# Transposed adjacency tiles loaded by converting DMAs from GpSimd into TensorE's tensor, without staging or copies

## The chip, the cores and the metric

One Trainium2 chip, all 8 NeuronCores, each with its own TensorE (PE), VectorE (DVE), ScalarE (ACT), GpSimd (POOL) and SyncE (SP). The metric is the device time of the slowest core in microseconds. The work is divided by graph: 16 graphs, two per core, no traffic between cores. Every core runs the same program on its own two graphs, called slot 0 and slot 1.

## The reference, cut to what matters

Four graph layers, each followed by a residual and a layer norm. x is 16 x 1024 x 256, adj is 16 x 1024 x 1024 with entries 0 or 1 in float32.

```python
# layers 0 and 2
norm = (sum(abs(adj), -1) + 1e-6) ** -0.5          # layer 2 without abs
f_hom = (adj @ ((x @ theta) * norm)) * norm
gate  = sigmoid(x @ W_t + b_t)
x = layernorm(x + elu(gate * f_hom + (1 - gate) * (x @ W_h)))
# layer 1: curr = x @ W.T; three times curr = (adj / row_sum) @ curr; out = sum of conv_w[k] * curr + b; leaky
# layer 3: out = adj @ (x @ weight) + bias
```

So each graph needs six products with its adjacency (one in layer 0, three in layer 1, one each in layers 2 and 3), and all of them use the same 4 MiB matrix, which stays in SBUF once it is loaded.

## The kernel before, in words

The program of a core is eight steps in the order layer 0 slot 0, layer 0 slot 1, layer 1 slot 0 and so on (`ORDER`). A step first puts x through the weights, 8 tiles of 128 nodes (`through_weights`, L462 and L476), then makes the product with the adjacency (`product`, L524). Each float32 operand of the dense side is split into a high part of float32r and a remainder (`f_hi` by ACT at L677 and L738, `f_lo` by DVE at L832), so that two passes of TensorE give float32 accuracy. The adjacency has to stand in SBUF as float32r: `adj[s]`, [128, 8 tiles, 1024], the weights operand of every product.

The adjacency comes in twice. `adj_rows` (rows on partitions) is needed for the degrees: ACT sums the absolute values of a row tile (`degrees`, L583), DVE collects bits that float32r could not hold (`mask`, L778 and L784). After the eighth row tile of a slot ACT adds up those marks (`mark`, L597), PE sums over partitions (L427) and DVE makes a flag of it (L791, L795); where it is zero, as with these inputs, the ordinary branch runs. `adj_t` (transposed) is what TensorE multiplies with.

Both pass through a ring of five stages of 512 KB, `stage_adj`, by DMAs that SP issues (L367) in the order of `PASSED` (L320): 8 row tiles of slot 0, 8 transposed tiles of slot 0, 8 row tiles of slot 1, 8 transposed tiles of slot 1. From the sixth on SP waits before each issue until the tile five places earlier has been used (`stage_free`, L356). Between them it issues the two halves of x of slot 1 and the weights of layer 1 (`second_weight`), after the 16th, 18th and 20th tile. A transposed tile is used by copying it, with rounding to float32r, from its stage into `adj[s]`. The tables `COPIES` and `ACT_COPIES` place these copies: in slot 0 DVE makes all 8 (one each in the turn of x tile 5, 6 and 7 and five after the last), in slot 1 DVE makes 6 (one each in the turn of x tile 3 to 6 and two after the last) and ACT two after the last. The DVE copy is L767, ACT's is L591.

TensorE waits for a copy in `product`: the blocks run over (m, t), the adjacency tile m and the output tile t; for the first two steps t = 0, 1, 2 are begun together (`BEGUN_TOGETHER`), so tile m is asked for after 3 x m blocks of two matmuls. Then t = 3 to 7 follow, each over all m, and after each the PE transposes a pair of x tiles of the next step (L419, `turn`).

POOL computes norms (`find_norms`, L999 and L1002), the gates (L1018), mixes gate and product (`mix`, L1025 and L1028) and finds the inverse deviation of the layer norm (`inverse_deviation`, L1035 to L1041). Each engine runs its list in written order, so whatever stands ahead in the list delays all behind it. DVE's residual and statistics of a step (`residual`, L898 and L902, L916, L921) wait for `mix` and for ACT's exponential (`exponential`, L643, L645).

## Time and profile before

| | |
|---|---|
| median of 3 runs | 341.4 us (340.65 to 342.46) |
| the profiled execution's own time | 340.34 us |
| its span, slowest core | 338.2 us |
| PE, DVE, ACT, POOL busy | 303.7, 231.2, 155.3, 149.4 us |
| DMA moved | 23.93 MB, all but 0.47 MB on one queue |

The own time is what the same clock as the runs' gave for that execution; the span goes from the first to the last instruction of the slowest core and is 2.1 us shorter. The profile's second part cuts the span into 40 slices of 8.5 us: a digit 9 is an engine busy for nine tenths or more. The DMA is busy in the first ten slices only, which is where both forms of both adjacencies come in; after that the program is nearly without DMA until the results are stored.

### The profile page before, as it was taken

Reading aid. Unit: us, or ns where it says so; the run is one execution under the profiler, and the core shown is the slowest. Engines: PE = TensorE matmul, PEld = TensorE weight load, DVE = VectorE, ACT = ScalarE, POOL = GpSimd, SP = SyncE. Lnnn points to the kernel's source line nnn. Section 1 sums busy time; section 2 is a strip of 40 time slices with the busy share of each in tenths; the row PEclk is TensorE's granted clock in tenths of the full one; section 3 lists DMA queues with packets and bytes.
Section 4 is the critical chain, followed back from the end, with each engine's and each line's share of the span. In section 5 each row is a group of like instructions: output and inputs, shape, how many; then the busy total and the mean of one; then the engine's idle time right before and its main releaser. Section 6 shows DMA issues by size and latency. Waiting matters only on the chain.

```text
span 338.2 us, 6088 instructions; the slowest of 8 cores (333.0 to 338.2 us)
## 1 busy us (share of the span) xinstructions
PE 303.7 (90%) x2244; PEld 287.4 (85%) x2244; DVE 231.2 (68%) x483; ACT 155.3 (46%) x337; POOL 149.4 (44%) x236
## 2 busy tenths in 40 slices
PE   2787898879895999999999999999999999799992
PEld 1676797757885999999999999989998999799991
DVE  0679479887899777438874445784598649977452
ACT  2678136686475344202533211375266626533622
POOL 0115057783587840001881000533656365984732
PEclk9999879999999799999999999999999999999998
DMA  6987996347500000000000000000000000000131
GB/s 189 309 292 195 278 323 236 123 145 245 210 0 2 2 0 2 0 2 2 1 2 0 2 0 2 0 4 0 2 0 3 0 2 0 1 2 2 43 144 68
DMA packets 6947, 23.93 MB, mean 71 GB/s; under 512 B 768, under 2 KB 1152, under 8 KB 6656
## 3 DMA queue, kind: packets, MB, share of 16 engines
q1 hardware_dynamic: 6912, 23.47, 21.8%
q8 instruction: 22, 0.36, 0.4%
q14 instruction: 13, 0.11, 0.1%
HBM read 21.37 MB, written 2.10 MB: 69 GB/s over the span
## 4 chain that ended last, share of the span: by engine, by line
PE 49%; DVE 23%; DMA 9%; POOL 7%; issue 5%; ACT 4%; SPq 1%; DVEq 0%; POOLq 0%; ACTq 0%
PE product_ps L524 36%; PE x_ps L462 5%; DMA stage_adj<-in_adj_t 5%; DVE y L902 5%; DMA stage_adj<-in_adj_rows 4%; DVE y L898 3%; DVE abs_adj L778 3%; PE product_ps L462 2%; DVE f_lo L832 2%; PE turn_ps L419 2%; PE product_ps L476 2%; POOL mixed L1028 2%; DVE xt_lo L817 2%; PE logit_ps L476 2%; DVE stats L916 1%
## 5 line engine op out<-in xcount | busy, mean ns | idle before, releaser
L524 PE MATMUL product_ps<-f_hi,adj 128*128 128x256 f32 x768 | 191.4, 289 | 5.0 <-DVE adj L767 2.3
L524 PE MATMUL product_ps<-f_lo,adj 128*128 128x256 f32 x768 | 187.8, 284 | 0.0
L524 PEld LDWEIGHTS product_ps<-f_hi,adj 128*128 128x128 f32 x768 | 148.7, 194 | 7.0 <-issue 4.5
L524 PEld LDWEIGHTS product_ps<-f_lo,adj 128*128 128x128 f32 x768 | 148.8, 194 | 0.0
L1035 POOL TENSOR_SCALAR rstd<-mean_var 128x2 f32<-128x2 f32 x32 | 8.8, 276 | 119.0 <-DVE mean_var L921 118.5
L652 ACT ACTIVATE x<-y,shift,rstd 128x256 f32<-128x256 f32 x63 | 34.2, 594 | 27.7 <-POOL shift L1041 27.7
L572 ACT ACTIVATE xt_hi<-turn_ps 128x512 fp32r<-128x512 f32 x32 | 18.9, 596 | 59.0 <-PE turn_ps L419 59.0
L832 DVE SCALAR_TENSOR_TENSOR f_lo<-product_ps,norms,f_hi 128x256 fp32r<-128x256 f32 x40 | 19.2, 479 | 27.4 <-ACT f_hi L738 25.7
L462 PE MATMUL x_ps<-w_hi,xt_hi 128*128 128x512 f32 (+1 forms) x80 | 29.6, 370 | 4.0 <-DVE w_lo L927 1.9
L817 DVE TENSOR_TENSOR xt_lo<-turn_ps,xt_hi 128x512 fp32r<-128x512 f32 x32 | 21.8, 684 | 13.7 <-ACT xt_hi L572 13.7
L738 ACT ACTIVATE f_hi<-product_ps,norms 128x256 fp32r<-128x256 f32 x32 | 14.5, 471 | 35.7 <-PE product_ps L524 35.7
L846 DVE SCALAR_TENSOR_TENSOR side<-product_ps,norms,side 128x256 f32<-128x256 f32 x48 | 22.6, 474 | 9.7 <-PE product_ps L524 9.7
L462 PE MATMUL x_ps<-w_lo,xt_hi 128*128 128x512 f32 (+1 forms) x80 | 29.2, 364 | 0.0
L462 PE MATMUL x_ps<-w_hi,xt_lo 128*128 128x512 f32 (+1 forms) x80 | 28.8, 360 | 0.0
L1025 POOL TENSOR_TENSOR mixed<-mixed,gate 128x512 f32<-128x512 f32 x16 | 21.1, 1318 | 15.4 <-DVE mixed L873 15.4
L419 PE MATMUL turn_ps<-identity,x 128*128 128x128 f32 x128 | 19.8, 283 | 8.2 <-DMA x<-in_x 6.7
L1028 POOL TENSOR_TENSOR mixed<-mixed,side 128x512 f32<-128x512 f32 x16 | 24.8, 1549 | 1.3
L1039 POOL TENSOR_TENSOR rstd<-rstd,minus_half 128x2 f32<-128x2 f32 x32 | 23.1, 723 | 2.7
L873 DVE SCALAR_TENSOR_TENSOR mixed<-product_ps,norms,side 128x256 f32<-128x256 f32 x32 | 14.7, 473 | 12.5 <-PE product_ps L524 12.3
L583 ACT ACTIVATE f_hi<-stage_adj 128x1024 fp32r<-128x1024 f32 x16 | 17.0, 1064 | 12.6 <-DMA stage_adj<-in_adj_rows 12.6
L419 PEld LDWEIGHTS turn_ps<-identity,x 128*128 128x128 f32 x128 | 15.3, 146 | 8.5 <-issue 7.5
L902 DVE SCALAR_TENSOR_TENSOR y<-expo,y 128x512 f32<-128x512 f32 x16 | 21.8, 1363 | 0.5
(93 smaller groups left out, 529.6 us busy)
## 6 DMA issues: line engine op xcount, KB each, us to landing
stage_adj<-in_adj_rows SPq DMA_DIRECT2D x16, 512.0 KB, 9.4
stage_adj<-in_adj_t SPq DMA_DIRECT2D x16, 512.0 KB, 5.4
x<-in_x SPq DMA_DIRECT2D x4, 512.0 KB, 10.6
stage_adj<-in_weights SPq DMA_DIRECT2D x1, 1024.0 KB, 5.1
out<-x SPq DMA_DIRECT2D x1, 1024.0 KB, 4.1
out<-x SPq DMA_DIRECT2D x3, 256.0 KB, 2.5
gate<-in_weights SPq DMA_DIRECT2D x1, 512.0 KB, 6.6
constants<-in_small SPq DMA_DIRECT2D x1, 258.5 KB, 7.7
```

The lines of the kernel that those rows point to most:

```text
L419: last = nc.tensor.transpose(turn_ps[u % 2][:, k, t * P:(t + 1) * P], xs[s][:, 2 * u + t, k * P:(k + 1) * P], identity[:, :])
L462: last = nc.tensor.matmul(x_bank(step, t)[:, 0:width * D], x_part[:, k, tile], w_part[:, k, first:first + width, :], start=n == 0, stop=n ...
L524: last = nc.tensor.matmul(product_bank(step, stage, t), block, f, start=(m == 0 and part is f_hi), stop=(m == T - 1 and part is f_lo))
L572: nc.scalar.activation(xt_hi[:, :, 2 * u * P:(2 * u + 2) * P], turn_ps[u % 2][:, :, :], ACT.Copy).then_inc(act_xt_hi.sem, 1)
L652: last = nc.scalar.activation(xs[step.slot][:, t, :], y_buffer(step, u)[:, t % 2, :], ACT.Identity, scale=rstd[:, t:t + 1], bias=shift[:, ...
L817: nc.vector.tensor_tensor(xt_lo[:, :, at], turn_ps[u % 2][:, :, :], xt_hi[:, :, at].bitcast(F32), ALU.subtract).then_inc(dve_xt.sem, 1)
L832: nc.vector.scalar_tensor_tensor(f_lo[:, b, t, :], source, scale, f_hi[:, b, t, :].bitcast(F32), ALU.mult, ALU.subtract).then_inc(dve_f.se ...
L846: nc.vector.scalar_tensor_tensor(side[:, t, :], source, norms[:, s, CONV + stage + 1, t:t + 1], side[:, t, :], ALU.mult, ALU.add).then_inc ...
L902: nc.vector.scalar_tensor_tensor(to, expo[:, u % 2], -1.0, to, ALU.add, ALU.add).then_inc(dve_y.sem, 1)
L1025: nc.gpsimd.tensor_tensor(mixed[:, u % 2], mixed[:, u % 2], pair(gate, u), ALU.mult).then_inc(pool_mul.sem, 1)
L1028: nc.gpsimd.tensor_tensor(mixed[:, u % 2], mixed[:, u % 2], pair(side, u), ALU.add).then_inc(pool_mix.sem, 1)
L1039: nc.gpsimd.tensor_tensor(at, at, minus_half[:, 0:2], ALU.pow).then_inc(pool_rstd.sem, 1)
```

## The change

SP now passes only the 16 row tiles through the ring. The 16 transposed tiles are loaded by DMAs that POOL issues, from float32 in HBM to float32r in `adj[s]`, each with a semaphore of its own; TensorE waits for that semaphore. All 16 copies by DVE and ACT are gone. The order on SP is now: row tiles of slot 0 (with the second half of x of slot 0 after the second), then after the eighth both halves of x of slot 1 and `second_weight`, then the row tiles of slot 1, each gated by its stage. POOL waits for the second half of x of slot 0, finds the first norms, and then issues its DMAs between its other work of step 0: three before `find_norms` of pair 1, two before that of pair 2, two before that of pair 3, one before the last gates (`LOADS`); then four of slot 1 ahead of `mix` 0, two ahead of `mix` 1 and two ahead of the first inverse deviation (`LATER_LOADS`). The branch for adjacencies that float32r can't hold waits for the loads instead of the copies; it does not run here.

```diff
+LOADS = {0: [(0, 0), (0, 1), (0, 2)], 1: [(0, 3), (0, 4)], 2: [(0, 5), (0, 6)], 3: [(0, 7)]}
+LATER_LOADS = {0: [(1, 0), (1, 1), (1, 2), (1, 3)], 1: [(1, 4), (1, 5)], 2: [(1, 6), (1, 7)]}
-        PASSED = [(s, whole, m) for s in range(SLOTS) for whole in (adj_rows, adj_t) for m in range(T)]
+        PASSED = [(s, m) for s in range(SLOTS) for m in range(T)]
@@ block.sync
-            for n, (s, whole, m) in enumerate(PASSED):
+            for n, (s, m) in enumerate(PASSED):
                 if n >= STAGES:
                     stage_free(*PASSED[n - STAGES])
-                sp.dma_start(stage_adj[:, n % STAGES, :], whole[s, m]).then_inc(staged[n % STAGES], 16)
-                if n == 2 * T - 1:
-                    load_half_x(1, 0)
-                if n == 2 * T + 1:
-                    load_half_x(1, 1)
-                if n == 2 * T + 3:
-                    sp.dma_start(second_weight, weights[:, FIRST]).then_inc(load_second, 16)
+                sp.dma_start(stage_adj[:, n % STAGES, :], adj_rows[s, m]).then_inc(staged[n % STAGES], 16)
                 if n == 1:
                     load_half_x(0, 1)
+                if n == T - 1:
+                    load_half_x(1, 0)
+                    load_half_x(1, 1)
+                    sp.dma_start(second_weight, weights[:, FIRST]).then_inc(load_second, 16)
@@ product, block.tensor
-                            pe.wait_ge(*copied(step.slot, m))
+                            pe.wait_ge(adj_loaded[step.slot][m], 16)
@@ block.scalar
-                    for m in ACT_COPIES[step.slot]:
-                        copy_tile(step, m)
@@ block.vector
-                        for m in COPIES[step.slot].get(t, []):
-                            copy_tile(step, m)
...
-                if step.layer == 0:
-                    for m in COPIES[step.slot][T]:
-                        copy_tile(step, m)
@@ block.gpsimd
+            def load_adj(s, m):
+                pool.dma_start(adj[s][:, m, :], adj_t[s, m]).then_inc(adj_loaded[s][m], 16)
...
             pool.wait_ge(half_set, 1)
+            pool.wait_ge(load_x[0][1], 16)
+            pool.sem_inc(waits_apart, 1)
...
                 for u in range(PAIRS):
+                    if step.place == 0:
+                        for tile in LOADS[u]:
+                            load_adj(*tile)
...
+                if step.place == 0:
+                    for tile in LATER_LOADS[0]:
+                        load_adj(*tile)
                 if step.gated:
                     mix(step, 0)
+                if step.place == 0:
+                    for tile in LATER_LOADS[1]:
+                        load_adj(*tile)
...
                     mix(step, 1)
+                if step.place == 0:
+                    for tile in LATER_LOADS[2]:
+                        load_adj(*tile)
                 inverse_deviation(step, 0)
```

## Rows read from the trace of the kernel before

**Rows 1.** The page: busy time, DMA and clock in 40 slices, queues.
```profile
PE 303.7 (90%) x2244; PEld 287.4 (85%) x2244; DVE 231.2 (68%) x483; ACT 155.3 (46%) x337; POOL 149.4 (44%) x236
GB/s 189 309 292 195 278 323 236 123 145 245 210 0 2 2 0 2 0 2 2 1 2 0 2 0 2 0 4 0 2 0 3 0 2 0 1 2 2 43 144 68
q1 hardware_dynamic: 6912, 23.47, 21.8%
```
**Rows 2.** The chain that ended last: start, length, what; first 90 us.
```profile
5.85 14.01 DMA stage_adj<-in_adj_rows
...
32.80 9.39 DMA stage_adj<-in_adj_t
42.21 0.70 DVE adj L767
43.05 5.02 PE product_ps L524 x28
...
78.78 8.01 DMA stage_adj<-in_adj_t
86.82 1.07 ACT adj L591
```
**Rows 3.** Timeline of PE: start, length, instruction, idle time before it.
```profile
17.06 1.03 PE L419 MATMUL turn_ps<-identity,x 128*128 128x128 f32 x8
32.10 0.19 PE L427 MATMUL turn_ps<-marks,ones 128*1 128x1 f32 x2 [1.82 <-ACT abs_adj L597]
35.95 0.30 PE L524 MATMUL product_ps<-f_hi,adj 128*128 128x256 f32 x1
...
43.05 0.55 PE L524 MATMUL product_ps<-f_hi,adj 128*128 128x256 f32 x1 [2.31 <-DVE adj L767]
43.40 0.41 PE L524 MATMUL product_ps<-f_lo,adj 128*128 128x256 f32 x1
43.62 0.41 PE L524 MATMUL product_ps<-f_hi,adj 128*128 128x256 f32 x1
47.20 0.28 PE L524 MATMUL product_ps<-f_hi,adj 128*128 128x256 f32 x1
47.31 0.28 PE L524 MATMUL product_ps<-f_lo,adj 128*128 128x256 f32 x1
...
75.15 0.39 PE L476 MATMUL product_ps<-w_hi,xt_hi 128*128 128x256 f32 x1 [0.83 <-DVE gate L825]
77.69 0.39 PE L476 MATMUL logit_ps<-w_hi,xt_hi 128*128 128x256 f32 x1 [0.17 <-DVE gate L825]
86.76 0.35 PE L524 MATMUL product_ps<-f_hi,adj 128*128 128x256 f32 x1 [0.50 <-ACT adj L591]
88.03 0.35 PE L524 MATMUL product_ps<-f_hi,adj 128*128 128x256 f32 x1 [0.32 <-ACT adj L591]
```
**Rows 4.** Stretches: length, engines' busy time, PE clock, DMA share, GB/s.
```profile
9.00:16.00 7.00, 5.48 (x17) 4.65 (x18) 4.86 (x8) 4.37 (x9) 0.95 (x2) 1.00 0.99 304
16.00:20.00 4.00, 4.00 (x29) 3.66 (x28) 1.83 (x3) 1.45 (x4) 0.00 (x0) 1.00 0.91 323
26.00:36.00 10.00, 8.18 (x39) 6.75 (x39) 8.25 (x15) 7.95 (x21) 4.46 (x6) 0.83 0.79 210
42.00:50.00 8.00, 6.95 (x46) 6.96 (x47) 5.54 (x9) 2.56 (x5) 3.79 (x3) 0.79 1.01 326
```
**Rows 5.** Timeline of SP: issue of the eighth transposed tile of slot 0.
```profile
34.34 0.33 SPq L367 DMA_DIRECT2D stage_adj<-in_adj_t  x1
```
**Rows 6.** Timeline of DVE: the last copy of slot 0, and x tile 3 of slot 1.
```profile
43.49 0.69 DVE L767 CAST adj<-stage_adj 128x1024 fp32r<-128x1024 f32 x1 [0.58 <-DMA stage_adj<-in_adj_t]
73.66 1.11 DVE L767 CAST adj<-stage_adj 128x1024 fp32r<-128x1024 f32 x1
```
**Rows 7.** Timeline of POOL, 14 to 72 us.
```profile
33.09 0.62 POOL L1018 TENSOR_SCALAR gate<-gate 128x512 f32<-128x512 f32 x1 [1.12 <-ACT gate L638]
46.13 1.30 POOL L1025 TENSOR_TENSOR mixed<-mixed,gate 128x512 f32<-128x512 f32 x1 [8.07 <-DVE mixed L873]
54.01 0.99 POOL L1035 TENSOR_SCALAR rstd<-mean_var 128x2 f32<-128x2 f32 x1 [1.92 <-DVE mean_var L921]
61.29 1.00 POOL L1035 TENSOR_SCALAR rstd<-mean_var 128x2 f32<-128x2 f32 x1 [1.93 <-DVE mean_var L921]
66.94 2.15 POOL L1028 TENSOR_TENSOR mixed<-mixed,side 128x512 f32<-128x512 f32 x1
71.02 1.28 POOL L1101 TENSOR_TENSOR w_lo<-y,w_hi 128x512 fp32r<-128x512 f32 x1
87.67 0.22 POOL L1035 TENSOR_SCALAR rstd<-mean_var 128x2 f32<-128x2 f32 x1 [4.86 <-DVE mean_var L921]
```

More of the change, by code:

```diff
@@ L211, in gnn_stack @@
         reload_pass = [sem(f"reload_pass{s}") for s in range(SLOTS)]
+        adj_loaded = [[sem(f"adj_loaded{s}_{m}") for m in range(T)] for s in range(SLOTS)]
         reload_adj = [sem(f"reload_adj{s}") for s in range(SLOTS)]
@@ L274, in gnn_stack @@
         pool_shift = signal("pool_shift", every(PAIRS))
-        by_dve = [sum(tiles.values(), []) for tiles in COPIES]
-        dve_copied = [sem(f"dve_copied{s}") for s in range(SLOTS)]
-        act_copied = [sem(f"act_copied{s}") for s in range(SLOTS)]
-        def copied(s, m):
-            if m in ACT_COPIES[s]:
-                return act_copied[s], ACT_COPIES[s].index(m) + 1
-            return dve_copied[s], by_dve[s].index(m) + 1
         def f_buffer(step, stage):
@@ L317, in looked_at, with stage_of @@
             return [(STEPS[s], m) for s in range(SLOTS) for m in LOOKS[s].get((step.place, in_products, t), [])]
-        PASSED = [(s, whole, m) for s in range(SLOTS) for whole in (adj_rows, adj_t) for m in range(T)]
-        def stage_of(s, whole, m):
-            n = PASSED.index((s, whole, m))
+        PASSED = [(s, m) for s in range(SLOTS) for m in range(T)]
+        def stage_of(s, m):
+            n = PASSED.index((s, m))
             return n % STAGES, n // STAGES + 1
@@ L353, in _, with stage_free @@
             sp.dma_start(constants[:, 0:D], small[:, 0:D]).then_inc(load_bias, 16)
-            def stage_free(s, whole, m):
-                if whole is adj_rows:
-                    sp.wait_ge(dve_masked.sem, dve_masked.at(STEPS[s], m + 1))
-                    sp.wait_ge(act_degree.sem, act_degree.at(STEPS[s], m + 1))
-                else:
-                    sp.wait_ge(*copied(s, m))
+            def stage_free(s, m):
+                sp.wait_ge(dve_masked.sem, dve_masked.at(STEPS[s], m + 1))
+                sp.wait_ge(act_degree.sem, act_degree.at(STEPS[s], m + 1))
                 sp.sem_inc(waits_apart, 1)
-            for n, (s, whole, m) in enumerate(PASSED):
+            for n, (s, m) in enumerate(PASSED):
                 if n >= STAGES:
                     stage_free(*PASSED[n - STAGES])
-                sp.dma_start(stage_adj[:, n % STAGES, :], whole[s, m]).then_inc(staged[n % STAGES], 16)
-                if n == 2 * T - 1:
-                    load_half_x(1, 0)
-                if n == 2 * T + 1:
-                    load_half_x(1, 1)
-                if n == 2 * T + 3:
-                    sp.dma_start(second_weight, weights[:, FIRST]).then_inc(load_second, 16)
+                sp.dma_start(stage_adj[:, n % STAGES, :], adj_rows[s, m]).then_inc(staged[n % STAGES], 16)
                 if n == 1:
                     load_half_x(0, 1)
+                if n == T - 1:
+                    load_half_x(1, 0)
+                    load_half_x(1, 1)
+                    sp.dma_start(second_weight, weights[:, FIRST]).then_inc(load_second, 16)
             sp.dma_start(constants[:, D:], small[:, D:]).then_inc(load_small, 16)
@@ L576, in degrees @@
             def degrees(step, m):
-                r, count = stage_of(step.slot, adj_rows, m)
+                r, count = stage_of(step.slot, m)
                 act.wait_ge(staged[r], 16 * count)
@@ L584, in degrees @@
                                      accum_out=sums[:, step.slot, 0, m:m + 1]).then_inc(act_degree.sem, 1)
-            def copy_tile(step, m):
-                r, count = stage_of(step.slot, adj_t, m)
-                act.wait_ge(staged[r], 16 * count)
-                nc.scalar.activation(adj[step.slot][:, m, :], stage_adj[:, r, :],
-                                     ACT.Copy).then_inc(act_copied[step.slot], 1)
             def mark(step):
@@ L615, in end_sums @@
                     for m in range(T):
+                        act.wait_ge(adj_loaded[s][m], 16)
+                        act.sem_inc(waits_apart, 1)
                         act.dma_start(abs_adj[:, :], adj_t[s, m]).then_inc(reload_pass[s], 16)
@@ L761, in _ @@
         def _(dve):
-            def copy_tile(step, m):
-                r, count = stage_of(step.slot, adj_t, m)
-                dve.wait_ge(staged[r], 16 * count)
-                nc.vector.tensor_copy(adj[step.slot][:, m, :], stage_adj[:, r, :]).then_inc(dve_copied[step.slot], 1)
             def mask(step, m):
-                r, count = stage_of(step.slot, adj_rows, m)
+                r, count = stage_of(step.slot, m)
                 dve.wait_ge(staged[r], 16 * count)
```

5 lines of the change are left out of this document (removed).

## The prediction

> **What bounds the kernel now.** I began with the page: PE is busy for 303.7 of 338.2 us and the DMA moves data only in the first 90 us [rows 1]. After that no load of the change exists, so the question is what the first 90 us gain or lose; from there PE is the bound, and a shift reaches the end undiminished. Next the chain that ended last, for that stretch: it runs through the row tiles up to 19.9 us, through the transposed tiles of slot 0 at 32.8 to 42.2 us with a DVE copy behind, and through those of slot 1 at 78.8 to 86.8 us with an ACT copy behind [rows 2]. Then PE's timeline for what it lost there: 2.31 us ahead of adjacency tile 6 of slot 0, and 0.50 and 0.32 us ahead of tiles 6 and 7 of slot 1; 0.83 us in x tile 3 of slot 1 on a DVE result [rows 3]. The stall in slot 0 also costs clock: behind it matmuls start 0.22 us apart (43.40, 43.62), where at 47.20 and 47.31 it is 0.12 at most, so the clock was at its lower level, 1.2 instead of 2.4 GHz, and the granted clock of 42 to 50 us is 0.79 [rows 3, 4]. The lower level lasts some 3 us, so about 1.3 us more: 3.6 us together. Last the stretches for the DMA: where requests are queued it moves 304 to 326 GB/s at a busy share near 1, at 26 to 36 us only 210 at 0.79, since SP waits for stages [rows 4]. So slot 0's product hangs on the DMA's rate and order more than on the copies.
>
> **The change part by part.**
>
> *Slot 0, arrival of the transposed tiles.* Ahead of the last of them (landed at 43.49 us, when its copy began [rows 6]) stand x of slot 0, 1024 KB; weights and bias, 896; 8 row tiles and 8 transposed tiles of 512: 10,112 KB or 10.35 MB. With the change SP no longer holds back what slot 1 needs: behind row tile 7 it issues at once 1024 KB of x and 256 KB of weights, then five row tiles of slot 1 as stages come free (the times at which transposed tiles 0 to 4 were issued until now), 3840 KB or 3.93 MB in all. Two queues now feed the same DMA engines; the trace has one [rows 1], so the share that the new queue gets is bounded from both sides. By 16 us some 3.7 MB have moved (first slice and a part of the second, [rows 1, 4]). At 325 GB/s the remaining 6.65 MB take 20.5 us, to 36.5; a landing comes later than the plain count of bytes, by some 0.9 MB or 2.7 us (row tile 3 ends at 19.86 us by [rows 2], when 4.95 MB had moved and only 4.06 stood up to it): 39.2 us if slot 1's data yield altogether. If all 3.93 MB go ahead, it is 12.1 us later: 51.3 us. With an equal share, half of them do: 45.3 us. The issue says the same: the eighth tile was issued at 34.34 us and took 9.1 us [rows 5, 6]; POOL comes to it only behind the third gates, which end at 33.71 [rows 7], and behind seven DMAs of its own; at 36 to 37 us plus 9 that is 45 to 46. I take 45.5 instead of 43.5: **+2.0 us**, with the stall and the slow clock as before. Ends: -3.6 (no stall, full clock) to +7.8.
>
> The Trainium skill (DMA: Bandwidth & Descriptors, Queues, rings and completion order) has each DMA engine take turns between its queues, a packet at a time; by it the sum would be the equal share. No run here shows it yet.
>
> *The start of slot 0.* The new wait for the second half of x can't hold the first norms for long: PE turns it at 17.06 us without idling before [rows 3], and the next row tiles come after it. The three first transposed tiles compete with row tiles 3 to 7, which the chain follows to 19.9 us [rows 2]; I reckon up to 2 us of delay of the product's start, from 35.95 to 38. Six tiles then take PE until 42.3, so this lies within the wait for tiles 6 and 7 and is not added. The copies taken away ahead of the product's start gain nothing: PE waited at 32.10 for ACT's mark (1.82 us, [rows 3]), which no copy precedes, and ran without a gap from there.
>
> *POOL's issues.* No row shows what an issue costs on POOL. Below, SP's takes 0.33 us [rows 5]; above, POOL's longest tile operation, 2.15; nearest, a POOL write of float32r on 128 partitions, 1.28 [rows 7]; I take 1.3. The first eight and the four behind them run in gaps (POOL waits 8.07 us until 46.13 [rows 7]), apart from the delay of the eighth tile above. The four at 46 to 60 us don't: they stand between the mixes and the inverse deviations on which the norms of slot 1, and so `f_hi` and PE at 65 to 72 us, depend. They cost 4 x 1.3 = 5.2 us; POOL's two waits for `mean_var` there, 1.92 and 1.93 us [rows 7], cover 3.85, since DVE's queue sets those times: **+1.3 us**. Ends: 4 x 0.33 is covered, 0; 4 x 2.15 = 8.6, +4.8.
>
> A POOL operation also gets longer when DVE is in the way: the same 128x2 operation takes 0.22 us at 87.67 and 0.99 at 54.01, under a DVE instruction that reads two tensors [rows 7]. DVE is busy for almost all of 50 to 60 us, so an issue may suffer likewise; this is in the upper end. The Trainium skill (SBUF — State Buffer, Who interferes with whom) says that GpSimd writes the descriptors of its DMAs through a port that DVE locks in its two-port modes, which plain fp32 copies enter; by it the 14 DVE copies removed were the worst neighbours, and the issues would stay near its fixed cost (DMA: Bandwidth & Descriptors, Latency and other measured facts: about 1 us to the first byte). By that price the four would be 4.0 us, almost covered, and the sum 1.2 us lower.
>
> *Slot 1.* Its eight tiles would be in place by about 60 us (4.2 MB behind slot 0's at 325 GB/s is 13 us, shared), long before 81. Gone are the waits of 0.50 and 0.32 us in the product; and in the turns of x tiles 3 to 6 the copies: the first takes 1.11 us [rows 6] directly ahead of the result PE waited 0.83 us for, and with it the next small wait of 0.17 at 77.69 [rows 3]: 1.0. Together 1.8; for the slower pace between the two product waits 0.2 more: **-2.0 us**. What is late next is DVE's residual chain at 88 to 105 us, which moves with the product. The residual of slot 0 that stood behind the copies at 84.9 us starts some 2 us earlier, no more than the product. Ends: -1.0 (if the ACT and POOL chain takes the place of the copies in x tile 3) to -3.0 (if the chain behind the residual gains too).
>
> *The sum.* 2.0 + 1.3 - 2.0 = +1.3 us on the profiled execution's own 340.34 us, 341.6. The median of the runs is 1.06 above that execution, so on the median: 341.4 + 1.3 = **342.7 us**.
>
> **The rivals.**
>
> A, the forecast: the transposed tiles of slot 0 share the DMA with slot 1's early data; +1.3 us; own range 340.5 to 345.5. For it: DMA near its highest rate for most of 9 to 42 us.
>
> B, slot 0 comes out even and POOL's issues are covered: an issue at or under 1 us, and a pace at 26 to 36 us that rises from 210 to 320 GB/s (1.1 MB more, 3.4 us of DMA) pays for what slot 1 puts in. Then only the -2.0 of slot 1 stays: 339.4.
>
> C, the other side: the new queue is served first. The tiles land by 40 us, PE's stall in slot 0 goes with its clock loss (-3.6), slot 1 gives -2.0 and half of POOL's +1.3 is covered: about -5, 336.4. Against it: issues on POOL wait for the gates. It decides from the point where the eighth tile lands before 42 us.
>
> D, POOL becomes the bound between 46 and 61 us: an issue takes 2.15 us or is held by DVE; +4.8 there, +2.0 in slot 0, -2.0: 346.2. For it the 0.99 against 0.22 us; it decides above 3.85 / 4 = 0.96 us an issue.
>
> E, the conversion slows the DMA engines: at half the rate 4.2 MB of slot 0 take 26 us instead of 13, minus what overlaps the start of the product some +10: 351. No row has a converting DMA, for or against. That the change doesn't remove what it says is excluded by the code: no copy is left to run.
>
> **How the numbers follow.** A 0.38, B 0.17, C 0.15, D 0.18, E 0.12. Faster or slower by over 0.5% is under 339.7 or over 343.1; a measurement of this kernel can't tell less from no change. A puts 0.20 within and 0.17 above, the rest below; B puts 0.02 within, 0.15 below; C is below; D and E are above. Faster 0.31, same 0.22, slower 0.47. The range is 336.5 to 349.5: it leaves out most of E, and C's lower half.
>
> **What would show it.** A: in the profile of the changed kernel PE idles ahead of an L524 matmul between 40 and 47 us, by a DMA into `adj`, and the product of slot 0 ends later than before; the DMA moves over 300 GB/s through 9 to 45 us. POOL's step: `mix` 1 of step 0 follows `mix` 0 with a gap of 2.6 us, and the inverse deviation no longer waits for DVE. Slot 1's: no wait ahead of L524 at 80 to 90 us, and L825 of x tile 3 ends 1 us sooner after L778. The prediction is wrong if slot 0's stall is gone, if POOL's gap is outside 0.3 to 2.2 us an issue, or if a tile takes over 15 us to land.

## The result and the profile after

| | before | after |
|---|---|---|
| median, lowest and highest of 4 runs each, us | 341.02 (340.31 to 342.46) | 347.16 (346.13 to 347.95) |
| ratio after / before, 95% interval | | 1.0159 [1.009, 1.0228] |
| profiled execution: own time, span of the slowest core | 340.34, 338.2 | 346.40, 344.6 |

The change makes the kernel slower by 6.1 us, 1.6%. (Some executions of the kernels below had the cores of one die at a lower clock and took some per cent longer; the ratios leave these out.) The forecast was +1.3 us; the time lies within the stated range, which is 13 us wide, and outside the forecast's own (340.5 to 345.5).

The page of after, in the same parts as [rows 1]:

```profile
PE 308.7 (90%) x2244; PEld 293.8 (85%) x2244; DVE 222.3 (65%) x469; ACT 153.3 (44%) x335; POOL 157.1 (46%) x252
GB/s 210 315 339 285 340 347 280 175 81 66 57 3 0 3 0 2 0 2 2 0 3 0 2 0 2 1 2 1 2 0 3 0 2 0 0 3 3 30 148 71
q1 hardware_dynamic: 4608, 15.08, 13.6%
q0 software_dynamic: 2304, 8.39, 7.8%
```

The 16 transposed tiles (8.39 MB) have moved to a second queue, DVE lost 14 copies and 8.9 us of work, and PE has 5.0 us more of work on the same 2244 matmuls, so its clock was lower (0.951 in the mean of the span, against 0.982). The DMA does its work earlier: slices 5 and 6 at 340 and 347 GB/s instead of 278 and 323.

The chain that ended last, first 70 us, against [rows 2]: it leaves the row tiles at 27.7 us and hangs on the eighth transposed tile of slot 0, issued at 32.55 and landed 15.10 us later.

```profile
18.52 9.17 DMA stage_adj<-in_adj_rows
...
32.55 15.10 DMA adj<-in_adj_t
47.78 4.87 PE product_ps L509 x22
...
63.52 3.97 issue
67.50 2.90 PE x_ps L447 x6
```

PE's timeline on the same core (0), the matmuls before which it idled, against [rows 3]. Instead of one wait of 2.31 us there are three, 5.61 together; the matmuls between them start 0.21 us apart (41.81, 42.02), where they do at 0.12 with the clock at its upper level.

```profile
41.81 0.41 PE L509 MATMUL product_ps<-f_hi,adj 128*128 128x256 f32 x1 [2.75 <-DMA adj<-in_adj_t]
42.02 0.41 PE L509 MATMUL product_ps<-f_lo,adj 128*128 128x256 f32 x1
...
44.42 0.55 PE L509 MATMUL product_ps<-f_hi,adj 128*128 128x256 f32 x1 [1.13 <-DMA adj<-in_adj_t]
...
47.78 0.55 PE L509 MATMUL product_ps<-f_hi,adj 128*128 128x256 f32 x1 [1.73 <-DMA adj<-in_adj_t]
...
67.50 0.77 PE L447 MATMUL x_ps<-w_hi,xt_hi 128*128 128x512 f32 x1 [3.97 <-issue]
```

The stretches, columns as in [rows 4]. From 42 to 50 us the granted clock is 0.50, the lower of its two levels (1.2 of 2.4 GHz) throughout, where before had 0.79, and PE is busy for 5.13 us instead of 6.95.

```profile
26.00:36.00 10.00, 7.46 (x38) 6.48 (x38) 5.29 (x11) 6.59 (x19) 4.04 (x9) 0.83 1.04 287
42.00:50.00 8.00, 5.13 (x22) 4.59 (x22) 1.42 (x4) 0.00 (x0) 0.42 (x1) 0.50 1.07 347
```

Since one core can mislead (below), here are the landmarks of TensorE, each the median over the eight cores of the time at which a part starts or ends in PE's timeline, in us. The last column is the start of layer 1; the rows of the experiments are read further down.

| kernel | product slot 0 starts | ends | weights slot 1 start | product slot 1 starts | ends | layer 1's product starts |
|---|---|---|---|---|---|---|
| before | 33.7 | 56.2 | 58.4 | 79.4 | 99.2 | 110.2 |
| after | 34.1 | 63.4 | 66.5 | 86.4 | 105.0 | 116.2 |
| e1_hold_slot1 | 33.9 | 63.2 | 67.3 | 86.6 | 105.2 | 115.8 |
| e4_issued_at_once | 35.0 | 63.3 | 66.2 | 86.0 | 104.7 | 115.6 |
| e3_slot1_only | 34.3 | 57.5 | 62.1 | 81.0 | 99.8 | 110.5 |
| e5_slot1_late | 33.5 | 56.0 | 57.8 | 79.4 | 101.8 | 112.2 |
| e6_extra_traffic | 33.0 | 54.8 | 61.5 | 81.3 | 100.6 | 111.4 |
| e7_ordered | 34.1 | 56.0 | 58.2 | 79.9 | 102.2 | 113.0 |
| e9_ordered_placed | 33.5 | 55.7 | 58.2 | 79.7 | 98.2 | 109.1 |
| e10_only_later | 33.9 | 62.5 | 64.6 | 86.5 | 105.1 | 115.6 |
| e8_slot1_placed | 33.6 | 56.3 | 58.5 | 80.3 | 98.8 | 110.0 |
| e11_mark_later | 34.5 | 56.7 | 59.0 | 79.9 | 98.5 | 109.5 |
| e12_marks_later_both | 33.6 | 55.7 | 58.1 | 79.7 | 98.3 | 109.1 |
| e13_last_three | 33.4 | 56.1 | 57.9 | 78.9 | 97.4 | 107.9 |

After against before: +7.2 us at the end of slot 0's product, +8.1 where slot 1's weights start, +7.0 where its product starts, +5.8 where it ends, +6.0 at layer 1; the runs' medians are 6.1 apart. So on the median core the loss is made by the end of slot 0's product, and slot 1 gives back 1.4 from there. The 0.9 between that end and the weights is a longer gap, 3.4 instead of 1.9 us on the median core, and it costs nothing. In before the gap is between 1.5 and 3.3 us on the eight cores, and from the end of slot 0's product to the start of slot 1's it is 23.2 us on every one of them; in after the gap is 2.8 to 3.9 and that stretch 22.8 or 22.9 on seven cores, 23.5 on core 0. Core 0 of before, whose product of slot 0 ends at 56.52, and core 6, where it ends at 53.48:

```profile
58.24 0.47 PE L462 MATMUL x_ps<-w_hi,xt_hi 128*128 128x512 f32 x1 [1.72 <-issue]
...
79.70 0.35 PE L524 MATMUL product_ps<-f_hi,adj 128*128 128x256 f32 x1 [0.64 <-issue]
```
```profile
56.76 0.47 PE L462 MATMUL x_ps<-w_hi,xt_hi 128*128 128x512 f32 x1 [3.28 <-issue]
...
76.67 0.35 PE L524 MATMUL product_ps<-f_hi,adj 128*128 128x256 f32 x1 [0.66 <-issue]
```

**Who used the DMA.** The two queues of after on core 0, from 20 us to the landing of the last transposed tile of slot 0 (packets, MB, share of the 16 engines):

```profile
q0 software_dynamic: 1274, 4.66, 53.3%
q1 hardware_dynamic: 1265, 4.36, 51.3%
```

And the same core's whole DMA up to the last tile's landing, in after up to 47.7 us and in before up to 41.8 us:

```profile
DMA packets 4198, 14.45 MB, mean 303 GB/s; under 512 B 450, under 2 KB 578, under 8 KB 4196
```
```profile
DMA packets 3180, 10.97 MB, mean 262 GB/s; under 512 B 346, under 2 KB 474, under 8 KB 3178
```

The engines served the queues packet by packet in turn, 1274 against 1265 (283 against 283 from 36 to 42 us, 278 against 276 from there to 47.7). 14.45 MB are the 10.35 that the prediction counted up to that tile, 3.6 of the 3.93 of slot 1 that SP had issued, and the first 0.5 of slot 1's own direct tiles. The DMA moved more per us than before (303 against 262 GB/s), and PE waited for the last tile behind 14.45 MB instead of 10.97.

### The profile page after: what moved, and what is told of

It reads as the page before. It is cut to its first block, busy times and chain, and to the rows that moved or that the text cites. A ratio compares the mean times of both kernels' runs of the same rounds, so it can differ in the third digit from the quotient of the medians.

```text
span 344.6 us, 6057 instructions; the slowest of 8 cores (340.5 to 344.6 us)
## 1 busy us (share of the span) xinstructions
PE 308.7 (90%) x2244; PEld 293.8 (85%) x2244; DVE 222.3 (65%) x469; ACT 153.3 (44%) x335; POOL 157.1 (46%) x252
## 3 DMA queue, kind: packets, MB, share of 16 engines
q0 software_dynamic: 2304, 8.39, 7.8%
## 4 chain that ended last, share of the span: by engine, by line
PE 57%; DVE 17%; DMA 10%; issue 5%; POOL 4%; ACT 4%; SPq 1%; DVEq 0%; POOLq 0%
PE product_ps L509 38%; PE x_ps L447 9%; DMA adj<-in_adj_t 4%; DVE y L869 4%; DMA x<-in_x 3%; PE product_ps L447 3%; DMA stage_adj<-in_adj_rows 3%; PE product_ps L461 3%; DVE y L865 3%; PE logit_ps L461 3%; PE turn_ps L404 2%; DVE f_lo L799 1%; DVE stats L883 1%; DVE mixed L840 1%; DVE stats L884 1%
## 5 line engine op out<-in xcount | busy, mean ns | idle before, releaser
L1000 POOL TENSOR_SCALAR rstd<-mean_var 128x2 f32<-128x2 f32 x32 | 8.1, 252 | 114.9 <-DVE mean_var L888 114.5
L557 ACT ACTIVATE xt_hi<-turn_ps 128x512 fp32r<-128x512 f32 x32 | 18.8, 595 | 69.2 <-PE turn_ps L404 69.2
L447 PE MATMUL x_ps<-w_hi,xt_hi 128*128 128x512 f32 (+1 forms) x80 | 31.2, 390 | 6.8 <-issue 4.0
L447 PE MATMUL x_ps<-w_lo,xt_hi 128*128 128x512 f32 (+1 forms) x80 | 30.6, 382 | 0.0
L447 PE MATMUL x_ps<-w_hi,xt_lo 128*128 128x512 f32 (+1 forms) x80 | 30.5, 381 | 0.0
L784 DVE TENSOR_TENSOR xt_lo<-turn_ps,xt_hi 128x512 fp32r<-128x512 f32 x32 | 21.8, 685 | 11.5 <-ACT xt_hi L557 11.5
L404 PE MATMUL turn_ps<-identity,x 128*128 128x128 f32 x128 | 19.8, 282 | 6.5 <-DMA x<-in_x 4.5
L447 PEld LDWEIGHTS x_ps<-w_hi,xt_hi 128*128 128x128 f32 x80 | 17.2, 215 | 8.8 <-issue 7.4
L993 POOL TENSOR_TENSOR mixed<-mixed,side 128x512 f32<-128x512 f32 x16 | 23.9, 1494 | 1.3
```

Of the source, the lines that this page charges most:

```text
L404: last = nc.tensor.transpose(turn_ps[u % 2][:, k, t * P:(t + 1) * P], xs[s][:, 2 * u + t, k * P:(k + 1) * P], identity[:, :])
L447: last = nc.tensor.matmul(x_bank(step, t)[:, 0:width * D], x_part[:, k, tile], w_part[:, k, first:first + width, :], start=n == 0, stop=n ...
L784: nc.vector.tensor_tensor(xt_lo[:, :, at], turn_ps[u % 2][:, :, :], xt_hi[:, :, at].bitcast(F32), ALU.subtract).then_inc(dve_xt.sem, 1)
L993: nc.gpsimd.tensor_tensor(mixed[:, u % 2], mixed[:, u % 2], pair(side, u), ALU.add).then_inc(pool_mix.sem, 1)
```

## The experiments

First theory: slot 0 loses because slot 1's data share the engines with its tiles; undone by issuing them later. Rivals: the issues on POOL come too late (e4), the conversion is slow, the copies' absence changes the other engines' order, and a second loss lies in the gap ahead of slot 1's weights (63.52 to 67.50 above). In the edits shown below, the count `waits_apart` that follows each wait is left out, and three dots stand for further lines.

**e1_hold_slot1.** SP holds slot 1's x, weights and rows back until tiles 4, 6 and 7 of slot 0 have landed.

```diff
                 if n == T - 1:
+                    sp.wait_ge(adj_loaded[0][4], 16)
                     load_half_x(1, 0)
+                    sp.wait_ge(adj_loaded[0][6], 16)
                     load_half_x(1, 1)
+                    sp.wait_ge(adj_loaded[0][7], 16)
                     sp.dma_start(second_weight, weights[:, FIRST]).then_inc(load_second, 16)
```

> The changed kernel, but SP issues the first half of x of slot 1 only when transposed tile 4 of slot 0 has landed, the second half after tile 6, and the weights of layer 1 and the row tiles of slot 1 after tile 7. Theory (the two queues share the DMA engines equally, and slot 1's early data took the half that slot 0's tiles needed): PE's wait for the last transposed tile ends at 40 to 42 us instead of 47 to 48, the product of slot 0 ends about 6 us earlier, and the time is 339 to 342 us. Rival (the converting DMAs or GpSimd's late issues are slow by themselves): the last tile still lands at 46 us or later, and the time stays at 345 to 348 us. A middle case: the row tiles of slot 1 now come late and the degrees of slot 1 are waited for, 342 to 345.

Measured 344.79 us against 339.64, ratio 1.0166 [1.014, 1.0191]: no faster. Yet the waits for slot 0's tiles are gone on three cores, and on the others the last of them ends at 41.5 us or earlier. Core 0, PE's timeline from 30 to 70 us, all idle times over 0.2 us, and two rows of DVE:

```profile
31.31 0.19 PE L418 MATMUL turn_ps<-marks,ones 128*1 128x1 f32 x2 [2.39 <-ACT abs_adj L580]
55.37 1.09 PE L410 MATMUL turn_ps<-identity,x 128*128 128x128 f32 x4 [7.01 <-DVE xt_lo L790]
61.30 0.66 PE L410 MATMUL turn_ps<-identity,x 128*128 128x128 f32 x4 [1.88 <-DVE xt_lo L790]
68.31 0.48 PE L453 MATMUL x_ps<-w_hi,xt_hi 128*128 128x512 f32 x1 [3.21 <-issue]
```
```profile
40.96 1.27 DVE L846 SCALAR_TENSOR_TENSOR mixed<-product_ps,norms,side 128x256 f32<-128x256 f32 x3 [4.75 <-PE product_ps L515]
52.87 0.69 DVE L757 TENSOR_SCALAR abs_adj<-stage_adj 128x1024 int32<-128x1024 int32 x1 [10.65 <-DMA stage_adj<-in_adj_rows]
```

DVE reads the first finished output at 40.96 us, where after does at 48.59 (row at the end): slot 0's tiles came in time. Then DVE stands 10.65 us at slot 1's first row tile, which its list has ahead of the turns that PE needs. SP's order was wrong the other way: the rows were held longest, though DVE asks for them first. The first part of the theory holds; the edit put a new wait in its place.

**e4_issued_at_once.** All eight tiles of slot 0 ahead of `find_norms` 1.

```diff
-LOADS = {0: [(0, 0), (0, 1), (0, 2)], 1: [(0, 3), (0, 4)], 2: [(0, 5), (0, 6)], 3: [(0, 7)]}
+LOADS = {0: [(0, m) for m in range(8)], 1: [], 2: [], 3: []}
```

> The changed kernel, but GpSimd issues all eight transposed tiles of slot 0 at once behind the first norms, instead of 3, 2, 2 and 1 between its other work. Theory (equal share): the tiles land sooner, the eighth at about 40 to 42 us since the new queue is never empty from 20 us on, while the row tiles 4 to 7 of slot 0, which share with them, land later by 2 to 4 us; product of slot 0 starts 1 to 4 us later and is no longer held in its middle; 342 to 345 us. Rival (the order on SP alone matters): no change against the changed kernel, 346 to 348.

Measured 344.01, 344.29, 355.48 and 356.97 us, which gives no ratio. The last wait for a tile of slot 0:

```profile
47.23 0.55 PE L509 MATMUL product_ps<-f_hi,adj 128*128 128x256 f32 x1 [1.43 <-DMA adj<-in_adj_t]
```

47.23 instead of 47.78 on core 0 (47.2 instead of 47.7 on the median core), and slot 0's product ends at 63.3, as in after. So the theory of this run fails: what decides is what stands in the other queue, and not when POOL issues.

**e3_slot1_only.** Slot 0 as in the kernel before, by stages and copies; only slot 1's transposed tiles directly, issued in step 0.

```diff
-        PASSED = [(s, whole, m) for s in range(SLOTS) for whole in (adj_rows, adj_t) for m in range(T)]
+        PASSED = [(s, whole, m) for s, whole in ((0, adj_rows), (0, adj_t), (1, adj_rows)) for m in range(T)]
+LATER_LOADS = {0: [(1, 0), (1, 1), (1, 2)], 1: [(1, 3), (1, 4), (1, 5)], 2: [(1, 6), (1, 7)]}
...
```

> The kernel before for slot 0 (staged and copied); only slot 1's transposed tiles are loaded by converting DMAs from GpSimd, issued when the copies of slot 0 are done: three ahead of the first mix, three ahead of the second, two ahead of the first inverse deviation. Theory (slot 1's part of the change gains 2.0 to 2.4 us and slot 0's part loses everything): 338.5 to 339.5 us where the kernel before takes 341. Rival (the gain of slot 1 is eaten by GpSimd's issues at 46 to 60 us or by contention with slot 1's row tiles): 341 or more.

Measured 340.47 us, ratio 1.0019 [1.0, 1.0038]. Slot 0 ends at 57.5, so six of after's seven us are gone with the direct load of slot 0. Slot 1's product takes 18.8 us instead of 19.8, but that gain is used up. Slot 0 ends 1.3 us later than in before: x and rows of slot 1 now share the DMA with slot 1's transposed tiles, DVE waits for a row tile (2.33 us at 46.41 on core 1), and the last turns in slot 0's product wait for DVE. Core 1, where PE waits longest (before has 0.8 to 2.4 us there):

```profile
56.00 0.66 PE L424 MATMUL turn_ps<-identity,x 128*128 128x128 f32 x4 [3.06 <-DVE xt_lo L824]
```

And slot 1's weights start 4.2 us behind slot 0's end (median of the cores) instead of 1.9.

**e5_slot1_late.** e3 with the same loads issued in step 1, behind the gap.

```diff
-LATER_LOADS = {0: [(1, 0), (1, 1), (1, 2)], 1: [(1, 3), (1, 4), (1, 5)], 2: [(1, 6), (1, 7)]}
+LATE_LOADS = {0: [(1, 0), (1, 1), (1, 2), (1, 3)], 1: [(1, 4), (1, 5)], 2: [(1, 6), (1, 7)]}
```

> As the run before it (slot 0 staged and copied, slot 1's transposed tiles by converting DMAs), but GpSimd issues them in step 1, four ahead of the first gates and two ahead of each of the next two, so that they begin at about 70 us, behind PE's branch out of the first product. Theory (that branch takes 3.1 to 5.0 us instead of 1.5 to 3.3 because PE's next instructions are fetched by the same DMA engines, then full of two queues' data): the gap is back at 2 us, the gain of slot 1, 2.0 to 2.4 us, is kept, and the time is 337 to 338 us where the kernel before takes 339.6. Rival (the longer gap comes from something else, or tiles that late are waited for in the product of slot 1): 339.5 or more.

Measured 342.56 us, ratio 1.0113 [1.0055, 1.017]: slower, as the last tiles now come too late and the product takes 22 us instead of 18.8 in e3. The gap is back at 2.0 us (median). PE's first matmul of slot 1's weights and the stretch of 55 to 59 us (columns as in [rows 4]), first of e3 and then of e5, core 0:

```profile
59.79 0.77 PE L467 MATMUL x_ps<-w_hi,xt_hi 128*128 128x512 f32 x1 [4.59 <-issue]
```
```profile
55.00:59.00 4.00, 0.20 (x2) 0.00 (x0) 3.79 (x8) 2.81 (x5) 2.08 (x2) 0.87 1.01 315
```
```profile
58.13 0.47 PE L467 MATMUL x_ps<-w_hi,xt_hi 128*128 128x512 f32 x1 [2.74 <-issue]
```
```profile
55.00:59.00 4.00, 1.26 (x8) 0.96 (x7) 3.79 (x8) 2.82 (x6) 2.07 (x2) 1.00 0.07 26
```

The other engines do the same in both; the DMA is at a share of 1.01 in the one and 0.07 in the other, and PE, which waits for no semaphore here, begins later under traffic, with its clock lower in the stretch (0.87). So the theory's cause of the gap, the traffic, holds, and its price is not to be seen: from the end of slot 0's product to the start of slot 1's it is 23.9 us on the median core in both, with a gap of 4.2 us and with one of 2.0.

The traces also show what PE stands behind. The profile has queues named "instruction", and one of them, q8, moves packets of 16 KB. In the traces of all 14 kernels, on each of the 112 cores, the last packet of q8 to land ahead of PE's first matmul of slot 1's weights lands 1.1 to 1.8 us before it (median 1.6), whether the gap is 0.7 us or 9.2. On core 0 of e5 that packet starts between 55.6 and 56.6 us and PE at 58.13:

```profile
q8 instruction: 1, 0.02, 5.8%
```

**e6_extra_traffic.** The kernel before, with four more transfers of 512 KB issued by ACT ahead of the gap, from HBM to a part of the result in HBM that is written again at the end; only SP waits for them, before it stores the results.

```diff
+                            if step.place == 0 and t == 5:
+                                for m in range(4):
+                                    part = slice(m % 2 * T // 2, (m % 2 + 1) * T // 2)
+                                    act.dma_start(out[m // 2, :, part, :],
+                                                  adj_t[1, m].rearrange("p (t d) -> p t d", d=D)).then_inc(extra, 16)
```

> The kernel before with four extra transfers of 512 KB from HBM to HBM, issued by ScalarE in output tile 5 of the first product, at about 55 us, which nothing waits for before the end. Theory (instruction fetches of PE's branch stand behind data on the DMA engines): PE's gap ahead of the first L462 of slot 1 grows from 1.5 to 3.3 us by 1 to 2 us on most cores, and the time by 1 to 2 us. Rival (the gap has nothing to do with traffic): the gap stays between 1.5 and 3.3 us.

343.38 and 354.08 us in two executions, so its time says nothing; the gap was 4.7 to 9.2 us on the eight cores. Core 7's first matmul of slot 1's weights, and its stretch of 58 to 62 us:

```profile
62.57 0.76 PE L465 MATMUL x_ps<-w_hi,xt_hi 128*128 128x512 f32 x1 [7.66 <-issue]
```
```profile
58.00:62.00 4.00, 0.00 (x0) 0.00 (x0) 3.08 (x5) 2.87 (x6) 3.61 (x7) 0.54 0.88 184
```

The product of slot 0 ends at 54.91 on this core, no packet of q8 starts from there to 60.0 us, and one starts between 60 and 61:

```profile
q8 instruction: 1, 0.02, 5.7%
```

Plain transfers on another queue do it as well, so it is traffic and not the kind of DMA. The four issues also held ACT for 3 to 5 us, but PE's 1.6 us behind the packet are the same here as elsewhere. A gap of this size does cost: slot 1's product starts 24.4 to 29.0 us behind the end of slot 0's, on the eight cores, instead of 23.2.

**e7_ordered.** All direct, as in after; slot 1's data between slot 0's tiles in the order in which they are used (x halves behind tiles 3 and 6, row tile 0 behind tile 4, the weights behind 7), slot 1's tiles in step 1.

```diff
+                if n == T:
+                    sp.wait_ge(adj_loaded[0][3], 16)
+                    load_half_x(1, 0)
+                    sp.wait_ge(adj_loaded[0][4], 16)
+                if n == T + 1:
+                    sp.wait_ge(adj_loaded[0][6], 16)
+                    load_half_x(1, 1)
+                if n == T + 2:
+                    sp.wait_ge(adj_loaded[0][7], 16)
+                    sp.dma_start(second_weight, weights[:, FIRST]).then_inc(load_second, 16)
...
```

> The changed kernel with the order of the transfers put right: SP issues the first half of x of slot 1 when transposed tile 3 of slot 0 has landed, the first row tile of slot 1 after tile 4, the second half of x and the second row tile after tile 6, the rest after tile 7; GpSimd issues slot 1's transposed tiles in step 1, at about 65 to 75 us. Theory (sharing by order is what the change lost): the product of slot 0 has no wait over 1 us, ends at 53 to 56 us, the branch gap is 2 to 3 us, and with slot 1's 2.0 to 2.4 us the time is 335 to 338 us. Rival (slot 1's first row tile or x comes too late for the middle of the product): a wait of several us ahead of the turns at 42 to 50 us, 339 to 343.

Measured 342.26 us, ratio 1.0081 [1.0056, 1.0106]. Slot 0's product ends at 56.0 us and the gap is 2.0: the loss of after in slot 0 is undone, but the time misses the 335 to 338 expected. What is left of the loss is that tiles of slot 1 issued at 68 to 78 us are late; PE on core 0:

```profile
76.73 0.19 PE L422 MATMUL turn_ps<-marks,ones 128*1 128x1 f32 x2 [1.57 <-ACT abs_adj L584]
84.28 0.36 PE L519 MATMUL product_ps<-f_hi,adj 128*128 128x256 f32 x1 [1.62 <-DMA adj<-in_adj_t]
85.89 0.36 PE L519 MATMUL product_ps<-f_hi,adj 128*128 128x256 f32 x1 [0.67 <-DMA adj<-in_adj_t]
```

**e8_slot1_placed, e9_ordered_placed, e10_only_later.** Slot 1's tiles placed between: three behind the last mix in POOL's list of step 0 (issued while PE passes the gap, their data after it), two and three in step 1. e8 is e5 with this, e9 is e7 with this, e10 is after with this alone.

```diff
+LATE_LOADS = {0: [(1, 0), (1, 1), (1, 2)], 1: [(1, 3), (1, 4)], 2: [(1, 5), (1, 6), (1, 7)]}
...
```

> Slot 0 staged and copied as before, slot 1 by converting DMAs, with the issues between the two earlier placings: three behind mix 2 of step 0 (about 59 us, when PE's branch is over), two behind mix 3 (69 us), three behind the second norms (71 us). Theory (slot 1 gains 2.0 to 2.4 us if its tiles neither run under the branch nor come late): branch gap 2 to 3 us, no wait over 0.5 us in the product of slot 1, 337 to 338.5 us where the kernel before takes 339.8. Rival (what is gained comes back as a wait for the last tiles or for ScalarE's mark, 1.57 us in the last placing): 339.5 or more.

> The changed kernel with slot 1's data behind slot 0's on SP (as in the ordered version) and slot 1's transposed tiles at 59, 69 and 71 us. Theory: the product of slot 0 ends at 56 us as before the change, the branch gap is 2 to 3 us, the product of slot 1 isn't held by its tiles: 337 to 338.5 us, so the whole loss of the change (6 us) was order, none of it the conversion or GpSimd's issues. Rival: 340 or more.

> The changed kernel with SP's order unchanged and only slot 1's transposed tiles moved, to 59, 69 and 71 us and later by what step 0 is late. Theory (two separate losses): the last tile of slot 0 is still waited for until 46 to 48 us, since slot 1's tiles stand behind it in the same queue anyway, and only the branch gap shrinks, from 3.2 to about 2 us: 345 to 346.5 us. Rival (slot 1's transposed tiles are what delays slot 0's): the product of slot 0 ends before 60 us, 341 to 343.

Measured side by side, before at 339.18 us: e8 338.45, ratio 0.9977 [0.9965, 0.9989]; e9 339.58, 0.9992 [0.9967, 1.0018]; e10 345.09, 1.017 [1.0143, 1.0197]. e9 has all 16 tiles direct, as the change has, and its time can't be told from before's: the 1.6% are gone with the order of the transfers. e9 and e10 differ in SP's order alone, and that is 5.5 us between them. e10 repairs only slot 1's direct loads: slot 0 still ends 6.3 us late, and the gap, down from 3.4 to 2.0 us, brings nothing, as slot 1's product starts at 86.5 (86.4 in after) though slot 0's ended 0.9 us earlier. e9 is slower than its expectation (337 to 338.5) and 1.1 us above e8, though its layer 1 starts earlier on the median core (109.1 against 110.0); why was not followed, so a small price of slot 0's direct loads is not excluded. Up to PE's last wait of slot 0, on core 0 of e9 (41.2 us) and of e10 (47.05 us):

```profile
DMA packets 3399, 11.78 MB, mean 286 GB/s; under 512 B 368, under 2 KB 496, under 8 KB 3397
```
```profile
DMA packets 4114, 14.10 MB, mean 300 GB/s; under 512 B 452, under 2 KB 580, under 8 KB 4112
```

With the tiles in time, slot 1's product takes 18.5 us in all three, 1.3 less than before. From the start of its weights to the start of the product it is 21.8 us in e8 instead of 21.0 before, and PE's timeline shows where: it stands at the marks' sum, which ACT reaches late. Counted from the end of slot 0's product it is 24.0 us in e8, e9 and e10 alike, 0.8 more than in before and 1.1 more than in after, so this placing costs about 1 us.

```profile
75.05 0.19 PE L432 MATMUL turn_ps<-marks,ones 128*1 128x1 f32 x2 [1.57 <-ACT abs_adj L602]
```

**e11_mark_later, e12_marks_later_both, e13_last_three.** e8 with the sum over the marks of slot 1 behind the last x tile instead of within it (e11), of both slots (e12), and e11 with slot 1's last three tiles issued one `find_norms` later (e13).

```diff
+                if t == T - 1 and step.layer == 0 and step.slot == 1:
+                    add_marks(step)
@@ e13
-                    if step.place == 1 and u == 0:
+                    if step.place == 1 and u == 1:
                         for tile in LATE_LOADS[2]:
```

> The last placing (slot 0 staged, slot 1 by GpSimd at 59, 69 and 71 us), but PE sums slot 1's marks between the two weight products of x tile 7 instead of ahead of tile 7. Theory (in x tile 6 PE now waits 1.57 us for ScalarE's mark, which eats the gain in the weight phase of slot 1): that wait falls under 0.5 us, the weight phase shrinks from 21.9 to 20.5 or 21 us, the time falls by about 1 us, to 337 to 337.8 us beside 339.2 of the kernel before. Rival (the wait only moves to the flag at the end of the phase): within 0.3 us of the version without it, 338.4.

> As that, with slot 0's marks moved likewise. Theory: slot 0's product waits for its transposed tiles anyway, so its earlier start (PE waits 1.8 us for the mark on nearly every core, and loses clock behind it) gives nothing: the product of slot 0 starts 1 to 2 us earlier and ends at the same 56 us; the time is that of the version with slot 1's alone. Rival (the start of slot 0's product does bound its end): 1 us faster.

> As the first of these three, but the last three issues stand behind the third norms of slot 1 instead of ahead of them. Theory (three issues and GpSimd's weight remainder delay those norms by 1.7 us, which held ScalarE 1.0 us in x tile 4): the weight phase of slot 1 shrinks by another 0.5 to 1 us, and the tiles, issued at 75 us, land by 81: 336.5 to 337.5 us. Rival (they land too late): a wait of 0.5 us or more in the product of slot 1 and no gain.

Measured, before at 339.54 us: e11 339.14, 0.9987 [0.9973, 1.0]; e12 338.71, 0.9978 [0.9961, 0.9995]; e13 338.31, 0.996 [0.9945, 0.9976]. e11's own edit is worth nothing that can be told: the wait only moves from the sum to what depends on it. Nor can e12 be told from e11: its product of slot 0 starts 0.9 us earlier and ends 1.0 us earlier, but the intervals of the two ratios overlap, and e8, with neither edit, starts at the same 33.6. Core 0 of e11, then of e13:

```profile
80.67 0.35 PE L531 MATMUL product_ps<-f_hi,adj 128*128 128x256 f32 x1 [1.06 <-DVE odd_graph L804]
```
```profile
79.39 0.36 PE L531 MATMUL product_ps<-f_hi,adj 128*128 128x256 f32 x1 [0.89 <-DVE odd_graph L804]
85.31 0.36 PE L531 MATMUL product_ps<-f_hi,adj 128*128 128x256 f32 x1 [0.65 <-DMA adj<-in_adj_t]
```

In e13 the three issues (1.72 us on POOL) no longer stand ahead of norms that slot 1's weights lead to, and slot 1's product starts 1.4 us earlier than in e8 (80.3) and 1.0 earlier than in e11 (79.9; counted from the end of slot 0's product it is 22.8 us, as in after, instead of 24.0), with 0.65 us of a wait for a tile as the price. It has the lowest ratio of all, 0.4% under the kernel before, and misses its own expectation (336.5 to 337.5 us). Layer 1 starts 2.3 us earlier on the median core and the time falls by 1.2 (the slowest core counts); where the rest goes was not followed.

## Why the prediction was right in kind and wrong in size

- **Slot 0's tiles, forecast +2.0, measured +7.2.** The failed step is "With an equal share, half of them do". The share was equal, 1274 packets to 1265, as the Trainium skill (DMA: Bandwidth & Descriptors, Queues, rings and completion order) has it, and the trace agrees. But an equal share lets as many bytes of the other queue through as the tiles themselves have, 4.2 MB, and of slot 0's own 6.16 MB on SP's queue 5.4 had moved by 20 us, so 0.8 were left ahead of slot 1's: the queue's 9.73 MB up to 47.7 us hold 3.6 of the 3.93 MB of slot 1, and not 1.97. With 3.6, the prediction's own working gives 39.2 + 3.6 / 0.325 = 50.3 us; it landed at 47.7, since the DMA moved 344 to 348 GB/s from 36 us on and the 2.7 us added for the lag were too many. (By 16 us 3.88 MB had moved in before, not 3.7, and by 19.86 us 5.13, not 4.95; the two cancel in the sum.) The control that "the issue says the same" was none: the eighth tile was issued at 32.55, earlier than forecast, and took 15.1 us and not the 9.1 of a lone queue. That is also over the 15 us which the prediction had named as a sign of being wrong.
- **"With the stall and the slow clock as before"** failed too: three waits of 5.61 us for one of 2.31, and the lower clock all through 42 to 50 us.
- **The core that was read.** Before's page shows its slowest core, 5, whose last wait ended at 43.05; on the eight cores it was 39.6 to 43.1, and the median 41.6. After has 46.7 to 48.8. Core 5 alone lost 4.0 us there, 4.3 at the end of slot 0's product and 2.6 of span (338.2 to 340.8). So of the 5.2 us by which this term missed, 2.3 are the term itself (bytes, waits and clock) and 2.9 the choice of a core whose last tile already came late.
- **The start of slot 0**, up to 2 us and not added: +0.5 us. Right.
- **POOL's issues, forecast +1.3, measured 0.** Rows of POOL's timeline in after, core 0, and the row of DVE named under e1:

```profile
36.50 2.18 POOL L957 DMA_DIRECT2D adj<-in_adj_t  x4
49.58 1.28 POOL L990 TENSOR_TENSOR mixed<-mixed,gate 128x512 f32<-128x512 f32 x1 [10.91 <-DVE mixed L840]
...
52.50 1.14 POOL L957 DMA_DIRECT2D adj<-in_adj_t  x2
...
56.61 1.13 POOL L957 DMA_DIRECT2D adj<-in_adj_t  x2
58.59 0.22 POOL L1000 TENSOR_SCALAR rstd<-mean_var 128x2 f32<-128x2 f32 x1 [0.85 <-DVE mean_var L888]
```
```profile
48.59 1.34 DVE L840 SCALAR_TENSOR_TENSOR mixed<-product_ps,norms,side 128x256 f32<-128x256 f32 x3 [12.93 <-PE product_ps L509]
```

  An issue takes 0.55 us, where I had put 1.3 from a float32r write. Four take 2.3 us, within the 3.85 of cover. The prediction's sign for this step, no wait for DVE ahead of the inverse deviation, failed with it: 0.85 us are left at 58.59. An issue takes 0.57 us under a DVE operation on two tensors (56.61) and 0.55 with DVE idle (36.50): the interference feared did not come. The Trainium skill (DMA: Bandwidth & Descriptors, Latency and other measured facts) has about 1 us to the first byte for a DMA from GpSimd. The prediction took that latency for POOL's own time, which is 0.55; the latency itself is longer here, as the last section tells. And e13 shows that issues do cost where nothing covers them.
- **The gap ahead of slot 1's weights** was not foreseen: 1.9 to 3.4 us on the median core, +0.9 on the landmarks. Of the moved loads I had weighed what they do to other data and not what they do to an engine that enters new code. The sum lost nothing by it, as the start of slot 1's product does not follow the gap (23.2 us behind slot 0's end on every core of before, 22.8 on most of after).
- **Slot 1, forecast -2.0, measured -1.4** from the end of slot 0's product to the end of slot 1's (43.0 to 41.6 us). The product itself goes from 19.8 to 18.5 us, as in e8, e9 and e10, so the waits for ACT's copies and their slower pace were worth 1.3. Ahead of it the forecast had 1.0 and the runs show 0.4 (23.2 to 22.8 us), which e13 shows too; with slot 1's issues placed ahead of norms (e8, e9, e10) it is 24.0, and ACT's mark takes the copies' place, as the lower bound of this term said.
- **The sum**: 7.2 + 0 - 1.4 = 5.8 us at the end of slot 1's product, 6.0 at layer 1, 6.1 by the runs. The terms missed by +5.2, -1.3 and +0.6. That the time still lies in the stated range is owed to the range's width.
- **The rivals.** C falls (packets in turn, no queue first). E falls: each queue took 51% of the engines for 0.70 and 0.69 MB from 36 to 40 us, so a converted byte costs what a plain one does.

```profile
q1 hardware_dynamic: 194, 0.69, 51.6%
q0 software_dynamic: 189, 0.70, 51.2%
```

  D named 346.2, close to the time, for a reason that is false: POOL bounds nothing between 46 and 61 us. B falls in slot 0, though its POOL half is right. A is the mechanism, with e9 and e10 as the proof: order repaired, 339.58; only the later loads moved, 345.09.

Apart from all this, the slowest cores of after lie on die 0, and there something is lost later. From the start of layer 1's product to the end, die 0's cores take 227.9 us (median) and die 1's 225.7, beside 225.4 in before (all cores); the granted clock from 230 to 270 us, with no DMA, is 0.93 or 0.94 on die 0 and 1.00 on die 1. In e1, e4 and e10, which move the same data by the same DMAs in another order, it is 1.00 on all eight cores. So this is not shown to be the change's doing, though die 0 was the longer one in all four executions of after, and it is worth 1.8 us of the slowest core's span (344.6 against 342.8 on die 1). Its cause stays open. On die 1 the median span is 5.3 us above before's (341.3 against 336.0).

## What to carry to other kernels

A ring of stages also sets the order in which data come: whoever takes it away for a second queue must put the order back by waits, with the data in the order in which the engines' lists ask for them, or early data of a later phase share the DMA byte for byte with those that TensorE is waiting for. In a sum with two queues, count for the foreign queue as many bytes as one's own until its work is used up, and read the term on all cores and not on the profiled one. A copy that runs beside other work and hides is worth little (1.3 to 1.7 us for 16 copies here). An idle time that a change makes longer is no loss until the next thing that has to be in time comes later: measure from landmark to landmark, past the gap.

## What was not expected of the hardware

- TensorE begins a new stretch of code later when the DMA engines are full: 2.0 us where core 0 has a DMA share of 0.07, 4.2 us where it has 1.01 (medians of e5 and e3), 4.7 to 9.2 with four more transfers (e6). The profile calls it "issue" and no semaphore is open. The matmul follows the landing of a 16 KB packet of the instruction queue q8 by 1.1 to 1.8 us on all 112 cores, so TensorE stands behind that packet; that the packet carries the code it enters is the queue's name and not shown. It starts late under traffic (e3 against e5), and no view shows whether it stands behind data in the DMA engines.
- A DMA issue took 0.55 us on POOL, 0.33 on SP [rows 5] (the median of its issues in before, 0.7 and more for some) and 0.8 to 1.2 on ACT (four in 3.05 us on core 0 of e6, and in 4.86 on core 7).
- The first direct tile, issued at 16.23 us, had moved only 0.04 MB by 20 us, with the DMA engines busy at 0.95 of the stretch. On the eight cores its first packet starts 1.7 to 4.6 us after the issue, while the other queue has row tiles outstanding.
